# Projections of a delta-rule attention layer: the order of heads and kinds within each four heads is changed

**Profile.** One profiled execution on the slowest core, in us unless ns is written; L12 is line 12 of the kernel. 1 busy time (PEld: TensorE's weight loads), 2 busy tenths in 40 slices (PEclk: granted clock), 3 DMA queues, 4 the chain that ended last, 5 costly groups with the idle time before them and its releaser, 6 DMA issues. The chain is left out here.

```text
span 1351.8 us, 17081 instructions; the slowest of 8 cores (1333.8 to 1351.9 us)
## 1 busy us (share of the span) xinstructions
PE 1105.0 (82%) x4491; PEld 673.5 (50%) x4491; DVE 999.6 (74%) x3220; ACT 667.9 (49%) x1730; POOL 574.1 (42%) x667
## 2 busy tenths in 40 slices
PE   1767766599999368999999998888889888657998
PEld 1323322278888325555555555545545545414575
DVE  5999989667777369888888878687986878873310
ACT  7999898356666244554444543453452444311110
POOL 0000000245555175335564455398597588833000
PEclk9777777699999778988889988797996899857999
DMA  3522211038668512211112211102102101007600
GB/s 85 164 71 81 89 63 39 29 106 228 196 200 209 162 41 71 71 71 40 63 40 71 79 68 43 48 32 79 47 32 79 47 33 47 1 1 244 211 0 16
DMA packets 57007, 111.46 MB, mean 82 GB/s; under 512 B 4576, under 2 KB 37696, under 8 KB 52560
## 3 DMA queue, kind: packets, MB, share of 16 engines
q1 hardware_dynamic: 54896, 92.02, 21.5%
q10 hardware_dynamic: 2016, 18.35, 4.1%
HBM read 83.83 MB, written 26.53 MB: 82 GB/s over the span
## 5 line engine op out<-in xcount | busy, mean ns | idle before, releaser
L1161 ACT ACTIVATE sc_X<-sc_pX,sc_mask 64x16 f32<-64x16 f32 (+4 forms) x768 | 138.7, 274 | 88.7 <-PE sc_pC L1042 85.9
L1270 DVE TENSOR_TENSOR sc_pC<-sc_tmp,sc_pC 128x56 f32<-128x56 f32 (+6 forms) x896 | 162.7, 193 | 13.4
L1263 DVE TENSOR_TENSOR sc_tmp<-sc_G,sc_pC 128x56 f32<-128x56 f32 (+6 forms) x896 | 157.3, 185 | 12.6
L933 POOL TENSOR_TENSOR sc_S<-sc_S,sc_Ab 128x1024 f32<-128x1024 f32 x28 | 65.7, 2348 | 194.7 <-issue 173.5
L306 ACT ACTIVATE f_lev<-f_m,f_half_of,f_less 128x1024 uint16<-128x1024 int32 (+2 forms) x102 | 137.3, 1455 | 13.5 <-PE f_po L266 6.9
L257 PE MATMUL f_pgu<-f_xnT,f_lev 128*128 128x512 f32 (+1 forms) x176 | 105.9, 769 | 44.5 <-DVE f_lev L363 44.5
L505 POOL TENSOR_TENSOR pr_wl<-ab_w,pr_wh 128x512 fp32r<-128x512 f32 x80 | 103.1, 1301 | 85.1 <-ACT pr_wh L551 85.1
L1082 PE MATMUL sc_pW<-sc_busy 128*128 128x512 bf16 x378 | 117.9, 441 | 20.5 <-DVE sc_S L1333 20.5
L628 DVE SCALAR_TENSOR_TENSOR pr_y<-pr_pp,pr_cw,pr_y 128x511 f32<-128x511 f32 (+1 forms) x144 | 94.8, 660 | 50.8 <-ACT pr_y L578 47.4
L886 POOL TENSOR_TENSOR sc_Dp<-sc_Dp,sc_a 128x64 f32<-128x64 f32 (+7 forms) x128 | 105.9, 827 | 15.2 <-DMA sc_b<-b_d 6.4
L1246 DVE TENSOR_TENSOR sc_pC<-sc_zt,sc_pC 128x128 f32<-128x128 f32 (+5 forms) x126 | 51.4, 408 | 81.9 <-PE sc_pC L1042 64.8
(11 more groups left out here) (181 smaller groups left out, 2440.6 us busy)
## 6 DMA issues: line engine op xcount, KB each, us to landing
ab_w<-in_W ACTq DMA_DIRECT2D x14, 1280.0 KB, 6.5
sc_Ab<-al_d SPq DMA_DIRECT2D x14, 1024.0 KB, 4.5
sc_b<-b_d SPq DMA_DIRECT2D x16, 512.0 KB, 5.4
f_idx<-in_idx SPq DMA_DIRECT2D x15, 512.0 KB, 4.4
ou_gu<-gu_d SPq DMA_DIRECT2D x1, 5504.0 KB, 40.8
gu_d<-f_lev SPq DMA_DIRECT2D x10, 512.0 KB, 2.9
k_d<-pr_k SPq DMA_DIRECT2D x4, 1024.0 KB, 5.7
v_d<-pr_v SPq DMA_DIRECT2D x4, 1024.0 KB, 8.9
```

Of the source, the lines that this page charges most:

```text
L1161: ins = act.activation(dst[..., n, :], src[..., n, :], ACT.Copy, scale=mask_[:, n:n + 1])
L1263: dve.tensor_tensor(tmp[g][:, :, 0:m], f, solved(g, c, j)[:, :, s:s + 1].broadcast_to([P, HG, m]), ALU.mult).then_inc(chain[g], 1)
L1270: dve.tensor_tensor(rb, tmp[g][:, :, 0:m], rb, ALU.add).then_inc(chain[g], 1)
```

**Old kernel.**

| what | value |
|---|---|
| time, median of 3 runs | 1362.38 us (1361.25 to 1370.83) |
| profiled execution: its time | 1353.81 us |
| profiled execution: span of core 1 | 1351.8 us |
| spans of the 8 cores | 1333.8 to 1351.9 us |
| TensorE busy | 1105.0 us (82%) |
| VectorE busy | 999.6 us (74%) |
| ScalarE busy | 667.9 us (49%) |
| GpSimd busy | 574.1 us (42%) |
| projections' matmuls, first to last start | 272.8 to 449.8 us |
| weights of projections, loads in this block | 14 of 1280 KB, median 6.5 us from issue to landing |
| k and v stores | 4 each of 1024 KB, median 5.7 and 8.9 us to landing |

**Task.**

```python
q = jax.nn.silu(_causal_depthwise_conv(x @ Wq.T, qconv_w, qconv_b))
k = jax.nn.silu(_causal_depthwise_conv(x @ Wk.T, kconv_w, kconv_b))
v = jax.nn.silu(_causal_depthwise_conv(x @ Wv.T, vconv_w, vconv_b))
a = jax.nn.sigmoid(x @ Wa.T + ba).reshape(b, t, H, DV)
beta = jax.nn.sigmoid(x @ Wb.T + bb)
o = _delta_scan(to_n(q), to_n(k), to_n(v), to_n(a), beta.transpose(0, 2, 1).reshape(b * H, t))
...
g = jax.nn.sigmoid(x @ Wg.T).reshape(b, t, H, DV)
o = (o * g).reshape(b, t, H * DV)
return o @ Wo.T
```

**Modification.** Within each four heads the units run q of all four, then k, v, a and g of all four. A weight load brings one matrix of four heads (1024 KB, 20 loads) where it brought five matrices of one head (1280 KB, 16 loads); the weights are laid out for it on the host. A group's store waits for the last of its own four units. The split of a unit's weights runs four units ahead, where it ran five ahead; each kind's convolution and its sigmoid are the same instructions as before.

```diff
--- before.py
+++ after.py
@@ -397,6 +397,8 @@
 
 
 MATS = "kvqag"
+ORDER = "qkvag"
+HC = 4
 
 BACK = K // 2 * 2
 
@@ -407,12 +409,13 @@
 
     with ExitStack() as ctx:
         s_ = Space(nc, ctx, "pr")
-        HC = 4
         M = len(MATS)
+        GROUPS = [(i, m) for i in range(H // HC) for m in ORDER]
+        UNITS = [(HC * i + j, m) for i, m in GROUPS for j in range(HC)]
         xn = s_.sb("xn", [P, TT, HID])
         xnT = s_.sb("xnT", [P, KH, T])
         xh, xl = (s_.sb(n, [P, KH, T], F32R) for n in ("xh", "xl"))
-        wh, wl = ([s_.sb(f"{n}{j}", [P, M, KH, P], F32R) for j in range(2)] for n in ("wh", "wl"))
+        wh, wl = ([s_.sb(f"{n}{j}", [P, HC, KH, P], F32R) for j in range(2)] for n in ("wh", "wl"))
         cw = s_.sb("cw", [P, H, 3, K + 1])
         bac = s_.sb("bac", [P, H])
         wb = s_.sb("wb", [P, KH, H])
@@ -440,18 +443,19 @@
         b_mm, b_sig, b_done = s_.sem("b_mm"), s_.sem("b_sig"), s_.sem("b_done")
         proj_done, conv_open, taps, conv_done = (s_.sem(n) for n in ("proj_done", "conv_open", "taps", "conv_done"))
         gate_done, silu_done, sig_done = (s_.sem(n) for n in ("gate_done", "silu_done", "sig_done"))
-        UNITS = [(h, m) for h in range(H) for m in MATS]
-        NCONV, NSIG = 3, 2
+        CONV = [n for n, (h, m) in enumerate(UNITS) if m in "kvq"]
+        CONV_NO = {n: i for i, n in enumerate(CONV)}
+        SIG_NO = {n: i for i, n in enumerate(n for n in range(len(UNITS)) if n not in CONV_NO)}
 
         def cols(m):
 
             return {"q": (T - TL - BACK, T), "g": (T - TL, T)}.get(m, (0, T))
 
         def conv_no(n):
-            return UNITS[n][0] * NCONV + MATS.index(UNITS[n][1])
+            return CONV_NO[n]
 
         def sig_no(n):
-            return UNITS[n][0] * NSIG + MATS.index(UNITS[n][1]) - NCONV
+            return SIG_NO[n]
 
         def res_of(h, m):
             return res[m][h // HC % 2][:, :, h % HC, :]
@@ -477,15 +481,13 @@
                   .then_inc(b_out, 16)
 
             sp.dma_start(x1.rearrange("(t p) h -> p t h", p=P), xt[:, TT - TO:, :]).then_inc(x_out, 16)
-            for i in range(H // HC):
-                hs = slice(i * HC, (i + 1) * HC)
-                for n in range(M * (HC * (i + 1) - 1), M * HC * (i + 1)):
-                    m = UNITS[n][1]
-                    if m in "kvq":
-                        sp.wait_ge(silu_done, conv_no(n) + 1)
-                    else:
-                        sp.wait_ge(sig_done, sig_no(n) + 1)
-                    sp.dma_start(dst[m][:, :, hs, :], res[m][i % 2][:, :, :, :]).then_inc(out[i % 2], 16)
+            for j, (i, m) in enumerate(GROUPS):
+                hs, n = slice(i * HC, (i + 1) * HC), HC * (j + 1) - 1
+                if m in "kvq":
+                    sp.wait_ge(silu_done, conv_no(n) + 1)
+                else:
+                    sp.wait_ge(sig_done, sig_no(n) + 1)
+                sp.dma_start(dst[m][:, :, hs, :], res[m][i % 2][:, :, :, :]).then_inc(out[i % 2], 16)
             sp.wait_ge(b_out, 32)
             sp.wait_ge(x_out, 16)
             for j in range(2):
@@ -499,10 +501,10 @@
             pool.tensor_tensor(rstd[:, :], ve[:, :], half[:, :], ALU.pow).then_inc(rstd_done, 1)
             for n, (h, m) in enumerate(UNITS):
 
-                i = MATS.index(m)
+                u, i = n // HC % 2, n % HC
                 pool.wait_ge(wh_done, n + 1)
-                after(pool, proj_done, n - 2 * M + 1)
-                pool.tensor_tensor(wl[h % 2][:, i, :, :], w[h % 2][:, i, :, :], wh[h % 2][:, i, :, :].bitcast(F32), ALU.subtract)\
+                after(pool, proj_done, n - 2 * HC + 1)
+                pool.tensor_tensor(wl[u][:, i, :, :], w[u][:, i, :, :], wh[u][:, i, :, :].bitcast(F32), ALU.subtract)\
                     .then_inc(wl_done, 1)
 
         @block.tensor
@@ -530,27 +532,27 @@
                     else:
                         pe.wait_ge(sig_done, sig_no(n - RP) + 1)
                 lo, hi = cols(m)
-                i = MATS.index(m)
-                passes = [(p[h % 2][:, i, k, :], q[:, k, lo:hi]) for k in range(KH) for p, q in ((wl, xh), (wh, xl), (wh, xh))]
+                u, i = n // HC % 2, n % HC
+                passes = [(p[u][:, i, k, :], q[:, k, lo:hi]) for k in range(KH) for p, q in ((wl, xh), (wh, xl), (wh, xh))]
                 for j, (p, q) in enumerate(passes):
                     last = pe.matmul(pp[n % RP][:, 0:hi - lo], p, q, start=(j == 0), stop=(j == len(passes) - 1))
                 last.then_inc(proj_done, 1)
 
         @block.scalar
         def _(act):
-            def load_w(h):
-
-                after(act, wl_done, M * (h - 1))
-                act.dma_start(w[h % 2][:, :, :, :], W[h]).then_inc(w_in[h % 2], 16)
+            def load_w(j):
+
+                after(act, wl_done, HC * (j - 1))
+                act.dma_start(w[j % 2][:, :, :, :], W[j]).then_inc(w_in[j % 2], 16)
 
             def split_w(n):
 
-                h, i = UNITS[n][0], n % M
-                act.wait_ge(w_in[h % 2], 16 * (h // 2 + 1))
-                after(act, proj_done, n - 2 * M + 1)
-                act.activation(wh[h % 2][:, i, :, :], w[h % 2][:, i, :, :], ACT.Copy).then_inc(wh_done, 1)
-
-            for n in range(M):
+                j, i = n // HC, n % HC
+                act.wait_ge(w_in[j % 2], 16 * (j // 2 + 1))
+                after(act, proj_done, n - 2 * HC + 1)
+                act.activation(wh[j % 2][:, i, :, :], w[j % 2][:, i, :, :], ACT.Copy).then_inc(wh_done, 1)
+
+            for n in range(HC):
                 split_w(n)
             for k in range(KH):
                 act.wait_ge(tp_done, k + 1)
@@ -566,7 +568,7 @@
                 act.activation(res_of(*UNITS[n]), conv_of(n), ACT.Sigmoid).then_inc(gate_done, 1)
 
             for n, (h, m) in enumerate(UNITS):
-                if m == MATS[0] and h % HC == 0 and h >= 2 * HC:
+                if m == ORDER[0] and h % HC == 0 and h >= 2 * HC:
 
                     act.wait_ge(out[h // HC % 2], 16 * M * (h // HC // 2))
                 act.wait_ge(proj_done, n + 1)
@@ -577,19 +579,20 @@
                     after(act, silu_done, conv_no(n) - RY + 1)
                     act.activation(y[conv_no(n) % RY][:, 0:hi - lo], p, ACT.Identity,
                                    bias=cw[:, h, i, K:K + 1], scale=cw[:, h, i, K - 1:K]).then_inc(conv_open, 1)
-                    if m in "vq":
+                    if n - 1 in CONV_NO:
                         gate(n - 1)
-                    if m == "v" and h + 2 < H:
-                        load_w(h + 2)
                 else:
+                    if n - 1 in CONV_NO:
+                        gate(n - 1)
                     if m == "a":
-                        gate(n - 1)
                         act.activation(res_of(h, m), p.rearrange("p (c t) -> p c t", t=SUP), ACT.Sigmoid,
                                        bias=bac[:, h:h + 1]).then_inc(sig_done, 1)
                     else:
                         act.activation(res_of(h, m), p.rearrange("p (c t) -> p c t", t=SUP), ACT.Sigmoid).then_inc(sig_done, 1)
-                if h < H - 1:
-                    split_w(n + M)
+                if n % HC == 1 and n // HC + 2 < len(GROUPS):
+                    load_w(n // HC + 2)
+                if n + HC < len(UNITS):
+                    split_w(n + HC)
 
         @block.vector
         def _(dve):
@@ -614,7 +617,7 @@
 
             for n, (h, m) in enumerate(UNITS):
                 if m not in "kvq":
-                    if m == "a":
+                    if n - 1 in CONV_NO:
                         silu(n - 1)
                     continue
                 i, lo, hi = MATS.index(m), *cols(m)
@@ -628,7 +631,7 @@
                     ins = dve.scalar_tensor_tensor(yt[:, j:wdt], p[:, 0:wdt - j], cw[:, h, i, K - 1 - j:K - j], yt[:, j:wdt],
                                                    ALU.mult, ALU.add)
                     ins.then_inc(taps if j < K - 1 else conv_done, 1)
-                if m != MATS[0]:
+                if n - 1 in CONV_NO:
                     silu(n - 1)
 
 
@@ -1643,7 +1646,7 @@
 
         s_ = Space(nc, ctx, "ab")
         xt, ident = s_.sb("xt", [P, TT, HID]), s_.sb("ident", [P, P])
-        w, w_in = [s_.sb(f"w{j}", [P, len(MATS), KH, P]) for j in range(2)], s_.sems("w_in", 2)
+        w, w_in = [s_.sb(f"w{j}", [P, HC, KH, P]) for j in range(2)], s_.sems("w_in", 2)
         quantised_ffn(nc, xt, ident, t["x"], t["lut"], t["idx"], gu_d, wd_d, t["W"], w, w_in)
         projections(nc, xt, ident, w, w_in, x1, t["live"], k_d, v_d, a_d, q_d, g_d, b_d, t["W"], t["conv"], t["ba"], t["Wb"], t["bb"])
 
@@ -1663,11 +1666,11 @@
     pieces = [np.stack([m[:, :, o * P:o * P + rows(o)] for m in (gate, up)], axis=1).reshape(P, -1) for o in range(OT)]
     down = np.concatenate([g["down_idx"].T, np.zeros((OT * P - INTER, HID), g["down_idx"].dtype)])
     pieces.append(down.reshape(OT, P, HID).transpose(1, 0, 2).reshape(P, -1))
-    per_head = lambda W: W.reshape(H, D, KH, P).transpose(0, 3, 2, 1)
```

(3 more changed lines are left out.)

**Predicted.** The prediction took TensorE, busy without a gap until 450 us, to set the loop's pace. It summed 10 us removed at the end and 1 us of stall to -9 us: 1353 us, with 1346 to 1362 us as the range.

**Effect.** Change in run time: -0.74%.

The changed kernel took 1360.76 us (median of 20 runs), the kernel before 1368.01 us (median of 20 beside it). Every ratio here rests on those runs alone in which no die was slowed by a lowered clock; theirs is 0.9926, with a 95% interval of 0.9897 to 0.9956: 6 to 14 us less. The profiled execution took 1355.58 us, its slowest core 1353.7 us.

What follows compares the result with a forecast made beforehand.

Steps and rivals of the forecast that it cites:

- The loop can't get shorter, TensorE sets its pace.: Projection loop: TensorE is busy without a gap until 450 us; its 960 matmuls and their widths stay, so no gain.
- The end shrinks by 10 us, as only the half-size g store is left.: After the last matmul: q, k, v and a have left earlier, next stage starts near 455 us, 10 us removed.
- the forecast's 4.6 us: From last matmul to next stage's load: 0.7 us last sigmoid, 2.9 us landing of the store, 1 us block's end.
- The burst of twelve convolutions stays hidden.: In the loop: VectorE falls back 1.9 us, perhaps 2 us more; four units of split weights and six banks hide it.
- I put 1 us of stall on late weights in all.: Ahead of the next q group: weights come with three narrow units of lead, costing 1 us of stall in all.
- Sum: -9 us.: Whole kernel: 10 us removed at the end, 1 us of stall added, giving 1353 us.
- If ScalarE holds the splits back in each of four rounds, at 4 us a round, the loop loses 16 us.: Rival in the loop: late weights and convolutions delay ScalarE's in-order splits, 16 us lost, kernel 1368 us; no own chance given.

Runs made afterwards that it cites:

- the last round by kind: Against the kernel before: first twelve heads run head by head with the loads of before, only the last four by kind; 0.9802, with more runs 0.9895.
- breaks alone: The kernel before, with the weights of heads 5, 9 and 13 loaded three units later, beside the four heads' stores; 1.0058 of the kernel before.

**Why the prediction came out right, and which step of it failed.**

The main cause: storing the last four heads' results by kind takes 10.6 us away between the last matmul and the next stage's first load (15.2 to 4.6 us), and weights that now come too late add 12.6 us inside the loop of matmuls, so that only part of what the early stores bring is left. Each was run without the other. With a third weight buffer, which leaves the early stores and removes the late weights, the kernel took 0.9852 (0.9793 to 0.9911) of the kernel before. With late weights alone, in the order of before, it took 1.0058 (1.0019 to 1.0098). With the change in full but the last stores held back until the last but one unit, it took 1.0017 (0.9956 to 1.0078). The first two multiplied give 0.991. Scaled from the 9.5 us that the late weights cost in that kernel's stretch to the 13 to 16 us in the changed one's, they give 0.993 to 0.995. The change was timed at 0.9926 and, in a second comparison on the chip of these first two ratios, at 0.9976.

1. "The loop can't get shorter, TensorE sets its pace." Right: without late weights it took 176.7 us where it had taken 177.3 us.
2. "The end shrinks by 10 us, as only the half-size g store is left." Right: from the last matmul to the scan's first load it was 15.2 us before and 4.6 us after (means of eight cores). That the forecast's 4.6 us came out is in part two errors that cancel: on the traced core the g store landed in 4.0 us, where 2.9 us had been taken from another stage, and the last sigmoid and the block's end took less than the 1.7 us put on them (0.4 and 0.5 us).
3. "The burst of twelve convolutions stays hidden." Right: with three weight buffers, and also with the stores moved out of the loads' way, TensorE had no idle time on any core, burst and all.
4. "I put 1 us of stall on late weights in all." This is the step that failed: it was 9.2 us of idle time and 3.4 us more at a lower clock, 12.6 us, and 16 us in a second pair of traces. The prediction named the short lead of three narrow units, but gave no time to the load itself and none to what runs beside it. The load at the border is issued just when the round's a and g stores go out. On the traced core it took 12.3 us. From its issue TensorE had six narrow units left, 8.5 us; 12.3 us of load, 0.6 us of split and 1.3 us of remainder make 14.2 us, 5.7 us more than it had, and it stood 5.9 us. In the old order a load at the same border was slow too (10.2 us), but TensorE had 16.0 us of other units, narrow and wide, between its issue and its need, and never stopped. With the stores moved away, still with two buffers, the loads at the border took 4.8 us on one core and TensorE stood on none of the eight, two of which ran at a granted clock of 1.00 throughout. So it takes both: the short lead and the stores beside it. The load is issued by ScalarE and the stores by SyncE. The Trainium skill, "DMA: Bandwidth & Descriptors", section "Issuing engines are not separate DMA queues", says that issuing from several engines saves only the issuing time; the 12.3 us against 4.8 us agree that the transfers share what moves them.
5. "Sum: -9 us." By the projections alone the sum should have been +2 us: in the trace the scan started 1.8 us later. That the kernel was timed 10 us faster all the same is not accounted for by any step of the prediction. The total was right by luck, while a term of it was off by 12 us. Luck is also in the range: the 1353 us were counted from 1362.38 us, the median of 3 runs, and the kernel before took 1368.01 us beside the changed one, so that 1360.76 us lie 1.2 us inside the upper bound of 1362 us.
6. "If ScalarE holds the splits back in each of four rounds, at 4 us a round, the loop loses 16 us." This rival of the forecast is the mechanism that came, at three borders, with breaks of 5.9, 3.6 and 1.7 us on the traced core. It was priced right as a rival and too low in the sum. The kernel of 1368 us that it was to give did not come: the end gave back nearly as much, and the time fell.

What stays open is the rest: the start of the scan, the stage behind the projections, moved by +1.8 and +3.8 us in two pairs of traces, the time by -0.74% (-1.03 to -0.44) and -0.24% (-0.82 to +0.34). Part may be scatter, as the kernel before timed against itself gave +0.42% (0 to +0.85). The changed kernel's scan was also 5 us shorter in both pairs, at a granted clock higher by 0.006; by the slope of 5.6 us for each 0.01 of clock, over the 88 cores traced, that explains all but 1 to 2 us. Why the clock was higher stays open. Breaks of TensorE ahead of the scan aren't shown to be the cause: with breaks alone the scan was 8.8 us shorter than in the trace of before on that chip, but over the timed runs the mean span of the eight cores rose by 7.6 us where the scan had started 9.5 us later, so that only 1.9 us were gained behind the start. Cores of one trace differ by some 20 to 30 us in their scans.

**What to carry to other kernels.**

When results are gathered and stored at the end of a stage, put the stores that can leave early early, and end on the smallest one: the end fell from 15.2 to 4.6 us. When an order is regrouped, recount each prefetch in time and not in units, at its narrowest stretch and with the transfers that run beside it: here a lead of 16.0 us had become 8.5 us, and a load took twice its median just there. A third buffer, or stores that step aside, then restores it; with the third buffer the kernel took 0.9852 of its time before, where the change alone took 0.9976 on the same chip. And when the time is that of the slowest of eight cores, compare the mean over the cores too: the two profiled executions differed by 1.8 us the wrong way in the slowest core and by 3.1 us the right way in the mean.

**What the runs showed of the hardware that was not expected.**

- In three of four traces on one chip, all of kernels with the new order, pairs of cores (0 and 1, 2 and 3, 6 and 7; once both pairs of a die) were granted a clock of 0.81 for half of the projections or more, and 130 us held 635 matmuls on such a core against 711 at 1.00. No trace of the kernel before (16 cores in two traces) or with only the last round by kind (16 cores) showed it, with TensorE as dense. But the kernel before was not traced on that chip, and no trace of the other chip shows 0.81 in the projections for any order, so what sets it off, order or chip, stays open.
- The Trainium skill, "TensorE: Matmul & The Clock Gate", section "Seeing it yourself", tells of a peak-current limit that takes a whole die to 13/16 of the clock once three of its cores run dense matmuls. The 0.81 agrees in size; the measurements differ in reach, as in the trace with three buffers two cores of a die had it and the two others stayed at 1.00, and as all eight cores ran the kernel before at 1.00.
- After a break of 5.9 us TensorE's matmuls took 0.76 and then 0.63 us instead of 0.39 us, at a granted clock of 0.50 (329 to 331 us), the lower of its two levels (1.2 GHz), and the 20 us window around it shows a granted clock of 0.89: a stall costs more than its idle time, here 12.6 us for 9.2 on the mean of the eight cores.
